# Two cross-attention layers on eight cores: joint products by halves of the contraction, a projection by column halves, and a new order of the opening

### What does this kernel compute?

```python
# layer 0: 32 query heads, 8 key/value heads, 16 dims each
q, k, v = x @ Wq + bq, ctx @ Wk + bk, ctx @ Wv + bv
attn = softmax(q @ k.T / sqrt(16) + mask)
y = (attn @ v) @ Wo + bo + x
x1 = (y - mean(y)) * rsqrt(var(y) + 1e-6) * gamma + beta
# layer 1: one head of 512 dims
q1, k1, v1 = x1 @ w_q.T, ctx @ w_k.T, ctx @ w_v.T
probs = softmax(q1 @ k1.T / sqrt(512))
out = x1 + alpha * (probs @ v1) @ w_o.T
```

### What does the change do?

It does seven things:

- 18 and 3 warm products instead of 8 and 7.
- `wv` is loaded behind `wq` and the mask, and the first element's values are computed behind the queries.
- The order of the 64 heads' work on TensorE, VectorE and ScalarE is new, and the second element's keys are finished later in it.
- The second element's projection goes by column halves into two banks, each with its own sum and statistics.
- eps is added on VectorE instead of GpSimd.
- The context product goes by pairs of tiles, its first two chunks ahead of the third, each behind its own wait.
- The joint products run half a contraction for all four tiles, then the other half.

```diff
+        Y_BANKS = (0, 3)
+        Y_PARTS = (((TAIL_BANKS[0][0], slice(0, H)),),
+                   ((Y_BANKS[0], slice(0, H // 2)), (Y_BANKS[1], slice(H // 2, H))))
...
-            sp.dma_start(wv[:, :, :], wv_d).then_inc(wv_in, 16)
             sp.dma_start(x_all[:, :, :, :], xT_d).then_inc(x_in, 16)
             sp.dma_start(wq[:, 0, :], wq_d[0]).then_inc(wq_in[0], 16)
...
             sp.dma_start(mask_n[0][:, :], mask_d[0]).then_inc(mn_in[0], 16)
+            sp.dma_start(wv[:, :, :], wv_d).then_inc(wv_in, 16)
...
+                half = j // 2
+                dst = claim(Y_BANKS[half], z_ok, half + 2)[0:L, 0:H // 2] if j % 2 == 0 else ps[0:L, Y_BANKS[half], 0:H // 2]
+                for i in (2 * (j % 2), 2 * (j % 2) + 1):
+                    mm = nc.tensor.matmul(dst, tokens(o_n, i), wo[:, i, H // 2 * half:H // 2 * (half + 1)],
+                                          start=(i == 0), stop=(i == J - 1))
+                if j % 2:
                     mm.then_inc(y_mm, 1)
...
-            def layer1_context(b, t):
-                if t == 0:
-                    pe.wait_ge(p1T_ok, 2 * (b + 1))
+            def layer1_context(b, pair):
+
+                tiles = (2 * pair, 2 * pair + 1)
+                if pair == 0:
                     pe.wait_ge(cn_in[b], 16)
...
+                    pe.wait_ge(p1T_ok, 2 * b + 1)
+                dst = [claim_tile(b, t, TAIL_BANKS[b][0], cxT_first, cxT_ok) for t in tiles]
+                for cs in ((0, 1), (2,)):
+                    if pair == 0 and cs == (2,):
+                        pe.wait_ge(p1T_ok, 2 * b + 2)
...
-            def joint_product(t, which, n, banks, src, taken, done):
-                if t == 0:
+            def joint_product(half, t, which, n, banks, src, taken, done):
+
+                if half == 0 and t == 0:
                     pe.wait_ge(w1_in[n], 16)
...
-                for k in range(KT):
+                for k in (2 * half, 2 * half + 1):
                     mm = nc.tensor.matmul(ps[:, bank, cs], which[:, k, P * t:P * (t + 1)], src[:, :, k, :],
...
-            def layer1_v(t):
+            def layer1_v(half, t):
                 if t == 0:
-                    pe.wait_ge(cxT_first, 1)
-                    pe.wait_ge(cxT_ok, 2)
...
+                    pe.wait_ge(cxT_ok, half + 1)
+                    if half == 0:
+                        pe.wait_ge(cxT_first, 1)
...
+            def layer1_o(half, t):
                 if t == 0:
-                    pe.wait_ge(uT_first, 1)
-                    pe.wait_ge(uT_ok, 1)
...
+                    pe.wait_ge((uT_first, uT_ok)[half], 1)
...
             pe.wait_ge(warm_ok, 1)
-            keep_warm(8, 4)
+            keep_warm(18, 4)
             for t in range(2):
                 keys(0, t)
-            keep_warm(7, 4)
+            keep_warm(3, 4)
             for t in range(2, 4):
                 keys(0, t)
-            for t in range(2):
-                values_of(0, t)
-            key_stack(0)
             for t in range(4):
                 queries(t)
+            values_of(0, 0)
+            key_stack(0)
+            values_of(0, 1)
+            query_stack(0)
             values_of(0, 2)
+            key_stack(1)
+            scores(0, 3)
             keys(1, 0)
...
+            scores(9, 10)
+            keys(1, 3)
...
             for t in range(4):
-                layer1_v(t)
+                layer1_v(0, t)
             for t in range(4):
-                layer1_o(t)
+                layer1_v(1, t)
+            for t in range(4):
+                layer1_o(0, t)
+            for t in range(4):
+                layer1_o(1, t)
...
+                for part, (bank, cs) in enumerate(Y_PARTS[b]):
+                    dve.wait_ge(y_mm, b + 1 + part)
+                    V.tensor_tensor(z[:, cs], ps[0:L, bank, 0:cs.stop - cs.start], xb[b][:, cs], ALU.add).then_inc(z_ok, 1)
+                    dve.wait_ge(z_ok, b + 1 + part)
+                    V.bn_stats(stats[:, part, :], z[:, cs]).then_inc(st_ok, 1)
...
+                V.tensor_scalar(ve[:, :], mv[:, 1:2], EPS, None, ALU.add).then_inc(ve_ok, 1)
...
-                pool.wait_ge(mv_ok, b + 1)
                 if b == 0:
                     pool.wait_ge(half_ok, 1)
-                G.tensor_scalar(ve[:, :], mv[:, 1:2], EPS, None, ALU.add).then_inc(ve_ok, 1)
                 pool.wait_ge(ve_ok, b + 1)
```

More of the change, by code:

```diff
@@ L376, in project_out @@
                         pe.wait_ge(wo_in, 16)
[L377 to L380, removed]
+                        claim(TAIL_BANKS[0][0], z_ok, 1)
+                if b == 0:
+                    mm = nc.tensor.matmul(ps[0:L, TAIL_BANKS[0][0], :], tokens(o_n, j), wo[:, j, :],
+                                          start=(j == 0), stop=(j == J - 1))
+                    if j == J - 1:
+                        mm.then_inc(y_mm, 1)
+                    return
+                half = j // 2
[4 more added lines that the diff above has]
+                if j % 2:
                     mm.then_inc(y_mm, 1)
@@ L449, in turn_p1 @@
                 mm.then_inc(p1_tr, 1)
-            def layer1_context(b, t):
-                if t == 0:
-                    pe.wait_ge(p1T_ok, 2 * (b + 1))
+            def layer1_context(b, pair):
+                tiles = (2 * pair, 2 * pair + 1)
+                if pair == 0:
                     pe.wait_ge(cn_in[b], 16)
[L455 to L460, removed]
+                    pe.wait_ge(p1T_ok, 2 * b + 1)
[3 more added lines that the diff above has]
+                        pe.wait_ge(p1T_ok, 2 * b + 2)
+                    for t, d in zip(tiles, dst):
+                        for c in cs:
+                            n = P if c < 2 else LAST
+                            mm = nc.tensor.matmul(tokens(d, t), cn[b][0:n, c, P * t:P * (t + 1)],
+                                                  p1T[b][0:n, c, :], start=(c == 0 and t == tiles[0]),
+                                                  stop=(c == SC - 1 and t == tiles[1]))
+                if b == 1 or pair == 1:
@@ L461, in layer1_context @@
                     mm.then_inc(cx_mm, 1)
-            def joint_product(t, which, n, banks, src, taken, done):
-                if t == 0:
+            def joint_product(half, t, which, n, banks, src, taken, done):
+                if half == 0 and t == 0:
                     pe.wait_ge(w1_in[n], 16)
                 bank, cs = banks[t], slice(B * L * (t % 2), B * L * (t % 2 + 1))
-                if bank not in banks[:t]:
+                if half == 0 and bank not in banks[:t]:
                     claim(bank, *taken[t])
-                for k in range(KT):
+                for k in (2 * half, 2 * half + 1):
@@ L470, in joint_product @@
                     mm = nc.tensor.matmul(ps[:, bank, cs], which[:, k, P * t:P * (t + 1)], src[:, :, k, :],
-                                          start=(k == 0), stop=(k == KT - 1))
-                if bank not in banks[t + 1:]:
+                                          start=(k == 0 and bank not in banks[:t]),
+                                          stop=(k == KT - 1 and bank not in banks[t + 1:]))
+                if half == 1 and bank not in banks[t + 1:]:
                     mm.then_inc(done, 1)
-            def layer1_v(t):
+            def layer1_v(half, t):
@@ L500, in _ @@
             keys(1, 0)
-            key_stack(1)
-            query_stack(0)
-            keys(1, 1)
             query_stack(1)
+            scores(3, 4)
             key_stack(2)
-            scores(0, 3)
-            for t in range(2, 4):
+            scores(4, 5)
+            for t in range(1, 3):
                 keys(1, t)
-            scores(3, 5)
+            scores(5, 7)
+            query_stack(2)
+            scores(7, 8)
             key_stack(3)
-            query_stack(2)
-            scores(5, 8)
@@ L515, in _ @@
             turn(1, 2)
-            scores(9, 11)
+            scores(9, 10)
+            keys(1, 3)
+            scores(10, 12)
             turn(2, 3)
-            query_stack(3)
-            turn(3, 5)
-            scores(11, 12)
+            scores(12, 13)
             values_of(1, 0)
-            scores(12, 13)
-            turn(5, 6)
             scores(13, 14)
             values_of(1, 1)
-            scores(14, 17)
+            scores(14, 15)
+            turn(3, 4)
+            scores(15, 16)
+            turn(4, 5)
             values_of(1, 2)
-            scores(17, 18)
+            scores(16, 17)
+            turn(5, 6)
+            query_stack(3)
             turn(6, 7)
-            scores(18, 19)
+            scores(17, 19)
             turn(7, 8)
-            scores(19, 21)
+            scores(19, 20)
             turn(8, 9)
-            scores(21, 22)
+            scores(20, 22)
             turn(9, 10)
[L536 to L540, removed]
+            scores(22, 24)
+            turn(10, 12)
+            scores(24, 27)
             turn(12, 13)
-            scores(26, 27)
-            turn(13, 14)
+            values(0, 0)
```

(176 more changed lines are left out.)

31 lines of the change are left out of this document (8 added, 23 removed).

### What did one profiled run look like?

The page is one execution under the profiler, slowest core; times in us unless marked ns, Lnnn a source line. Parts: engine busy times, 40 slices in busy tenths (PEclk is TensorE's granted clock), DMA queues, the critical chain, the costliest instruction groups (busy, mean ns, idle before and its releaser), DMA issues.

```text
span 125.8 us, 2149 instructions; the slowest of 8 cores (119.7 to 125.8 us)
## 1 busy us (share of the span) xinstructions
PE 112.6 (89%) x765; PEld 86.7 (69%) x765; DVE 65.2 (52%) x203; ACT 59.7 (47%) x132; POOL 16.7 (13%) x30
## 2 busy tenths in 40 slices
PE   5679999988999967899999879999999999889791
PEld 1145999866986446557774669565878969779690
DVE  5400156798789679879698970162731313110121
ACT  4000422799999988999998973000001312201000
POOL 7910096002000000160002000000400000000000
PEclk9999999999999999999999995999999999999999
DMA  3999900689950799999920000000000000000012
GB/s 94 159 299 307 282 34 0 198 234 281 200 108 4 132 284 297 320 382 389 424 96 0 0 5 0 0 0 0 0 5 0 0 0 0 0 5 0 0 64 66
DMA packets 5769, 14.70 MB, mean 117 GB/s; under 512 B 1088, under 2 KB 3232, under 8 KB 5120
## 3 DMA queue, kind: packets, MB, share of 16 engines
q1 hardware_dynamic: 5760, 14.57, 39.5%
HBM read 12.99 MB, written 1.58 MB: 116 GB/s over the span
## 4 chain that ended last, share of the span: by engine, by line
PE 51%; issue 21%; ACT 16%; DMA 5%; DVE 4%; POOL 1%; POOLq 0%; SPq 0%; DVEq 0%
ACT sc L915 10%; PE ps L470 9%; PE ps L422 6%; PE ps L350 5%; DMA cT<-in_ctxT 5%; PE ps L458 4%; PE ps L273 4%; PE ps L283 4%; PE ps L437 4%; ACT pr L909 4%; PE ps L368 3%; PE ps L337 3%; PE ps L295 2%; PE ps L378 2%; ACT ks L899 1%
## 5 line engine op out<-in xcount | busy, mean ns | idle before, releaser
L915 ACT ACTIVATE sc<-sc,nmx 100x361 f32<-100x361 f32 x64 | 34.6, 603 | 0.1
L696 DVE CUSTOM_DVE_ANT_0 sc<-ps,mask_n 100x361 f32<-100x361 f32 x64 | 31.0, 529 | 3.0 <-PE ps L337 1.2
L350 PE MATMUL ps<-ident,sc 100*128 100x100 f32 x192 | 24.6, 258 | 3.4 <-ACT sc L915 1.9
L350 PEld LDWEIGHTS ps<-ident,sc 100*128 100x128 f32 x192 | 19.9, 144 | 10.6 <-ACT sc L915 6.4
L337 PE MATMUL ps<-ks,qs 128*100 128x362 f32 x64 | 20.3, 376 | 1.1 <-issue 1.1
L909 ACT ACTIVATE pr<-ps 128x400 f32<-128x400 f32 x40 | 19.1, 504 | 4.3 <-PE ps L350 4.2
L337 PEld LDWEIGHTS ps<-ks,qs 128*100 128x100 f32 x64 | 9.6, 166 | 3.5 <-issue 1.9
L422 PEld LDWEIGHTS ps<-x_all,w1q 128*128 128x128 f32 x64 | 8.7, 215 | 0.9 <-issue 0.7
L368 PE MATMUL ps<-pr,va 128*32 128x400 f32 (+1 forms) x96 | 8.9, 503 | 0.3 <-ACT pr L909 0.3
L283 PE MATMUL ps<-cT,wkc 128*128 128x362 f32 x16 | 7.1, 561 | 2.0 <-DMA cT<-in_ctxT 2.0
L422 PE MATMUL ps<-x_all,w1q 128*128 128x100 f32 x64 | 8.9, 298 | 0.0
(11 more groups left out here) (85 smaller groups left out, 131.9 us busy)
## 6 DMA issues: line engine op xcount, KB each, us to landing
cn<-in_ctx SPq DMA_DIRECT2D x2, 768.0 KB, 12.7
cT<-in_ctxT SPq DMA_DIRECT2D x4, 362.0 KB, 8.5
wq<-in_wq SPq DMA_DIRECT2D x4, 256.0 KB, 9.7
wo<-in_wo SPq DMA_DIRECT2D x1, 1024.0 KB, 9.2
w1q<-in_w1q SPq DMA_DIRECT2D x1, 1024.0 KB, 13.0
w1k<-in_w1k SPq DMA_DIRECT2D x1, 1024.0 KB, 15.7
w1v<-in_w1v SPq DMA_DIRECT2D x1, 1024.0 KB, 17.7
w1o<-in_w1o SPq DMA_DIRECT2D x1, 1024.0 KB, 20.2
```

What stands on the lines that cost most here:

```text
L350: mm = nc.tensor.matmul(tokens(dst, j), sc[:, (J * g + j) % SC_SLOTS, P * c:P * (c + 1)], ident[0:L, 0:L], is_transpose=True, start=True, ...
L696: V.tensor_tensor_reduce(out=sc[:, i % SC_SLOTS, 0:S], in0=ps[0:L, HEAD_BANKS[i % len(HEAD_BANKS)], 0:S], in1=mask_n[b][0:L, :], scale=1.0 ...
L915: A.activation(t, t, ACT.Exp, bias=nmx[:, i:i + 1], scale=-1.0).then_inc(ex_ok, 1)
```

### How long did it take before?

| what | value |
|---|---|
| time, median of 2 runs | 127.46 us (127.35 to 127.58) |
| profiled execution: its time, and the span of its slowest core | 127.66 us, 125.8 us |
| spans of the eight cores | 119.7 to 125.8 us |
| busy: PE / PEld / DVE / ACT / POOL | 89% / 69% / 52% / 47% / 13% |
| chain that ended last: PE / issue / ACT / DMA / DVE | 51% / 21% / 16% / 5% / 4% |
| first score product begins at | 23.60 us |
| ACT busy in 50 to 60 us | 9.98 of 10 us |
| granted TensorE clock in 70 to 80 us, and in every other stretch | 0.83, 1.00 |
| PE busy in 90 to 100, 100 to 105, 105 to 110, 110 to 115, 115 to 120 us | 9.63 of 10; 5.00, 4.43, 4.50, 4.28 of 5 |

### Faster or slower?

The edit saved 3.4% of the run time.

The changed kernel takes 123.53 us, median of 11 runs (123.0 to 124.6); the kernel before, timed beside it, takes 127.82 us (10 runs, 126.9 to 128.7). The ratio is 0.966, 95% interval 0.962 to 0.971: faster, by 4.3 us. The profiled execution has spans of 118.1 to 122.0 us on the eight cores, against 119.7 to 125.8 before.

The account below looks back on a forecast made before the run. The prediction took TensorE to bound the opening and nearly fill the tail, and ScalarE to bound the middle. Opening 2.5 plus tail 1.5 gave 4.0 us; with 0.4 for the clock it forecast 123.1 us, range 121.0 to 125.4.

Parts of the forecast that it names:

- the opening: Start to first score product, TensorE taken as limit: that product comes 1.6 to 3.2 us earlier, 2.5 in the likely case.
- the tail: Last part of the kernel, TensorE nearly full, so only its gaps can be won: 1.5 us gained.
- a stretch at a lower clock: The stretch with a granted clock of 0.83 may go or stay: 0.4 us counted for it.
- the largest term: In the tail, the joint products no longer wait for the last copy: 0.50 and 0.72 us.
- The context product: In the tail, it starts behind the first of two copies: about 0.2 of its 0.57 us gained.
- Projection, normalization: In the tail, normalization loses half its sums and GpSimd's 0.78 us, but TensorE had few gaps: 0.3 us gained.
- eps on VectorE: In the tail's normalization, GpSimd's 0.78 us goes; counted within the normalization's 0.3 us.
- The middle should carry that: The middle, bound by ScalarE, passes on the opening's 2.5 us because the transfers behind the queries move up too.
- its strongest way to fail: Second element's keys still return through DRAM at 46.9 us, losing the opening's gain: 126.0 us; within 2% had chance 0.18.
- The end: Residuals and result transfers come closer together at the end of the kernel: 0.2 us lost.
- Load order: In the opening, queries start at once or when their loads land, instead of at 14.70 us; values follow them.

### Why was the prediction right in its time, and where its steps missed?

The forecast was 123.1 us (121.0 to 125.4), made of 2.5 us from the opening, 1.5 from the tail and 0.4 for a stretch at a lower clock. Measured were 123.5 us. That the sum held so closely is in part luck: misses of both signs met. Between the slowest cores of the two profiled executions the first score product comes 3.07 us earlier, the middle from there to the second element's projection is 1.37 longer, the tail from there to the last residual (VectorE's last addition before the results are sent) 2.33 shorter and the end 0.19 longer: 3.8 us in all.

**Main cause.** The tail, the one part of the gain that every core has: it makes 2.33 of the measured 4.3 us. It takes 37.85 us where it took 40.17, on all eight cores, and the old kernel with only the new tail ran at 0.988 (0.981 to 0.995) of its time, 2.1 us by the medians. Of the 2.33 us the halved joint products make 1.67: with them whole again and all else changed, 1.67 us came back on every core. The remainder of the measured 4.3 us is read, not shown: it belongs, as the profiles have it, to the opening of the cores whose load of the context landed late. Where single changes were timed side by side, the 18 warm products added 0.55 us to the new tail's gain (123.49 against 124.04 us), which is not clear of the noise, and the kernel before took 126.1 and 126.3 us there instead of 127.8. Why it took longer beside the changed kernel stays open; every kernel with 18 warm products and the new tail whole stayed between 123.0 and 123.5 us in median.

**Tail, forecast 1.5 us: the direction and the places were right, the largest term was mis-sized.** For the joint products the prediction added their idle times, 0.50 and 0.72 us. Measured were 0.67 and 0.92 us start to start, and 0.07 behind the last one. An idle time in the record begins where the last product's modelled end lies; a product that follows without a wait starts before that end, by 0.16 us at the first joint product of the changed kernel (108.14 against 108.30). The distance between starts shows the whole cost. The context product gave 0.13 us of a forecast 0.2. Projection, normalization and what follows to the first context product gave 0.52 us of a forecast 0.3.

**eps on VectorE gave little.** From the end of the aggregated statistics to the scaled rows it was 1.61 us (88.76 to 90.37) and is 1.36 (86.50 to 87.86). GpSimd lost the addition, 0.78 us, but its power now takes 0.99 us instead of 0.56. Before, VectorE stood idle beside it; now it starts beside VectorE's centering, as the addition did before. That is the stretch in the profile after:

```profile
86.29 0.21 DVE L760 BATCH_NORM_AGGREGATE mv<-stats 100x2 f32<-100x12 f32 x1
86.53 0.15 DVE L764 TENSOR_SCALAR ve<-mv 100x1 f32<-100x1 f32 x1
86.61 0.74 DVE L767 SCALAR_TENSOR_TENSOR z<-z,mv,rows 100x512 f32<-100x512 f32 x1
86.77 0.99 POOL L1100 TENSOR_TENSOR rstd<-ve,half_c 100x1 f32<-100x1 f32 x1 [14.54 <-DVE ve L764]
87.86 0.88 DVE L773 SCALAR_TENSOR_TENSOR xb_all<-z,rstd,rows 100x256 f32<-100x256 f32 x2 [0.52 <-POOL rstd L1100]
```

GpSimd's instruction ends 0.4 us behind VectorE's, and VectorE waits 0.52 us for it. The Trainium skill, "Advanced Engine Details and Errata", section "GPSIMD Details", says that the Pool engine shares a read and a write interface with DVE and conflicts with DVE instructions that have two SBUF inputs; the centering has two, and the trace agrees with 0.99 against 0.56 us. The reading has a limit: the first element's power, which began beside the mask instruction and met the centering half-way (from 71.93 us, the power from 71.65), took 0.57 us.

**Opening, forecast 2.5 us: the first score product moved as far as forecast or farther, but for a cause that the prediction did not name.** On the slowest core it moved by 3.07 us (23.60 to 20.53), on the latest by 4.0 (24.90 to 20.91). The prediction read one core and took TensorE for the limit there; but on that core too TensorE had stood idle for 2.05 us until the context landed, ahead of its first key products at 7.09 us. Before, the eight cores fall in two groups: four begin their first score product at 20.2 to 20.9 us, four at 23.6 to 24.9. The opening before, core 1 and then core 3:

```profile
1.45 3.60 PE L264 MATMUL ps<-warm 128*128 128x512 bf16 x8 [1.45 <-DVE warm L803]
7.13 2.75 PE L283 MATMUL ps<-cT,wkc 128*128 128x362 f32 x4 [2.09 <-DMA cT<-in_ctxT]
9.68 3.14 PE L264 MATMUL ps<-warm 128*128 128x512 bf16 x7
12.65 1.38 PE L283 MATMUL ps<-cT,wkc 128*128 128x362 f32 x4
```

```profile
1.45 3.58 PE L264 MATMUL ps<-warm 128*128 128x512 bf16 x8 [1.45 <-DVE warm L803]
4.84 1.41 PE L283 MATMUL ps<-cT,wkc 128*128 128x362 f32 x4
6.08 1.67 PE L264 MATMUL ps<-warm 128*128 128x512 bf16 x7
7.82 1.49 PE L283 MATMUL ps<-cT,wkc 128*128 128x362 f32 x4
```

On core 1 the first key products started 2.3 us later. On both cores the first eight warm products ran at half pace (3.60 and 3.58 us for eight). On core 3 no gap followed, and the pace rose. On core 1 TensorE stood idle for 2.09 us until the context landed, and its next products still ran at half pace: four key products in 2.75 instead of 1.41 us, seven warm ones in 3.14 instead of 1.67. Seven products of 512 columns in 3.14 us are about 1.1 columns a ns, near the lower of the two levels, 1.2 GHz; seven in 1.67 are 2.1, toward 2.4. The granted-clock row says 1.00 for both cores here, so the pace has to be read from the products. Eighteen warm products fill the gap: on all eight cores the first element's keys then run at full pace (1.38 to 1.49 us for four), and end at 10.3 to 11.4 us instead of 9.3 to 14.0. The late cores gain by this and the early ones lose: with the warm products alone in the old kernel all first score products began at 21.1 to 22.3 us. The Trainium skill, "TensorE: Matmul & The Clock Gate", section "What's actually happening", says that the throttled state is the default and that activity releases it; the trace agrees, with 3.58 us for core 3's first eight warm products and 1.67 for its next seven.

**"The middle should carry that": this step failed.** The prediction had the middle, as bound by ScalarE, hand the opening's gain on to the end, because the transfers would move up too. On the slowest core the middle became 1.37 us longer. The gain reached the end only in part, and three things took it back.

- From the first score product to the second projection it takes 58.28 us on a core that neither waits nor loses clock (core 4 of the changed kernel), where it took 57.07 (core 3 of the kernel before): 1.2 us. This goes with the new order of the 64 heads' work: the changed kernel and its two variants that kept this order, with old load order or with whole joint products, took 58.20 us or more on every core; the kernels in the old order, with new warm products, new tail or both, took as little as 57.04 to 57.06. New order, loads and place of the values win about as much ahead of it: with warm products and tail but all of these as before, the first score products began at 21.0 to 22.2 us, in the changed kernel at 19.5 to 20.9. That would explain why warm products and tail alone reached the changed kernel's time, 123.49 us. Which part of the order costs it is not shown. As the trace reads, the first half of the second element's value product, 2.15 us of TensorE, stood ahead of the last score products and now stands behind them; this was not tried by itself.
- Some cores wait for the second element's keys, which go through DRAM and back. On the slowest core the wait grew from 1.06 to 2.26 us, and the granted clock was 0.87 in 40 to 50 us, with the fall behind the wait (1.00 in 46 to 47, 0.50 in 48 to 50). The prediction had named this as its strongest way to fail: that the change finishes these keys later in the order. It does. Start of the last store on the slowest core, before and after (from the DMA issues, us):

```profile
30.09 0.46 SPq L193 DMA_DIRECT2D k_dr<-k_l  x1
30.58 0.45 SPq L196 DMA_DIRECT2D k_dr<-k_l  x1
```

  The first score product came 3.07 us earlier, but the store left 0.49 us later: 10.05 us behind that product instead of 6.49. What the wait costs is shown in part: the old kernel with only the warm products changed ran at 1.000 (0.995 to 1.006) of its time, and at 0.991 (0.988 to 0.994) when its second element read other data that needed no return. The old opening without the wait was not tried, and with the old opening and the new tail three cores waited 1.58 to 1.94 us too, so the wait is not the warm products' doing alone. The chain of waits of the changed kernel shows the way (start, us):

```profile
30.58 7.68 DMA k_dr<-k_l
38.26 0.02 issue
38.28 0.56 SPq L209
38.83 0.04 issue
38.88 7.32 DMA ks<-k_dr
46.19 0.09 issue
46.28 0.38 PE ps L340
```

  From the store's issue to the first score product are 15.7 us, and no compute engine is in them. From this issue to the landing of the last key are 15.6 us here, and 10.3 to 13.7 on the other seven cores, of which only one waits, 0.30 us.
- The end. The prediction set 0.2 us for result transfers that follow each other closely. That loss is about 0.2 us at most, as the old kernel with only the new tail showed (2.25 to 2.49 us from the last residual to the end). In the changed kernel it is 2.3 to 3.4 us, and with the old tail and 18 warm products 2.25 to 3.26. What these two share is that the cores end within 4 us of each other. That the transfers of several cores meet there is a reading, not a test.

**The lower clock, forecast 0.4 us: mis-sized, and hidden in the middle.** Its stretch left the slowest core's middle (0.83 in 70 to 80 us before), but another came behind the longer wait. What it cost shows on core 0 of the kernel before, which had the same 0.83 in 70 to 80 us and no wait: its middle took 58.61 us, 1.54 more than core 3's. On the slowest core the middle was 2.74 us over core 3's, 1.68 of it beyond the wait of 1.06; in the changed kernel it is 2.90 over core 4's, 0.64 beyond the wait of 2.26. So the clock gave back about 1 us there, an estimate from these differences.

**Load order** was one of the prediction's reasons for earlier queries. With the load of `wv`, the values and ScalarE's first key copies put back in their old places the changed kernel took 123.0 us: they are not needed for the gain.

### What carries over to other kernels?

Read the opening on every core before forecasting a kernel whose time is that of the slowest one: a term that is real on the late half of the cores is nothing on the other half, and what holds there may be the load, not the engine. Price a removed wait by the distance between starts, not by the idle time in the record. When an early stage gets faster, look for the next long way in the kernel, here 15.7 us through DRAM, and see when it sets out in the new order and when it arrives. To price a wait, take it out of the kernel before as well, not only out of the changed one.

### What was not expected of the hardware?

- Eight warm products at half pace (3.60 us) and a gap of 2.1 us on TensorE were followed by products still at half pace: 2.75 us for four instead of the 1.41 without a gap.
- A 100 x 1 power on GpSimd took 0.56 us when VectorE stood idle and 0.99 us when it began beside a VectorE instruction with two SBUF inputs, on all eight cores; the addition of eps took 0.78 us beside that instruction and 0.23 us, for the first element, beside VectorE's mask instruction, which has one input in PSUM.
- The last store of the second element's keys landed 3.7 to 7.7 us after its issue on the eight cores of one execution of the changed kernel; the slowest core is the one with 7.7.
- From the last residual to the end 2.24 to 2.27 us when the cores end up to 6 us apart, and up to 4.1 us with warm products and new tail in the kernel before, where they end within 2.7 us. No run separates the reasons.
